# Cached keys and values regrouped per batch in HBM, with keys loaded already turned

## The chip, the cores and the metric

The kernel runs on one core of a Trainium2 chip. TensorE (PE) multiplies, VectorE (DVE), ScalarE (ACT) and GpSimd (POOL) do the work on elements, SyncE (SP) issues most of the transfers, and sixteen DMA engines carry them. The metric is the device time of one execution in microseconds (us), the median of several.

## The reference, cut to what matters

Eight batches of 128 tokens, width 512, pass through four residual layers: x = x + layer(x). Layers 0, 1 and 3 are dense products with low-rank adapters. Layer 2 is attention over a paged cache, and it takes nearly all the time:

```python
q = rope(rmsnorm(x @ Wq.T))            # 32 heads of 128
k, v = rope(rmsnorm(x @ Wk.T)), x @ Wv.T   # 8 key-value heads
kc = k_cache[block_table]              # 64 pages of 32 tokens, 16 pages for each batch: 512 keys
vc = v_cache[block_table]
scores = einsum(q, concat(kc, k)) * SCALE     # 512 cached + 128 new keys
scores = where(valid, scores, -1e30)          # cache_seqlens for each batch
out = softmax(scores) @ concat(vc, v) @ Wo.T
```

All arithmetic is float32. The kernel gets that from products of parts: each operand is split into a high and a low part, and three products (high·high, high·low, low·high) are added.

## The kernel before

Attention runs in 64 steps, one for each pair of key-value head (group) and batch: n = 8 · group + batch. A step has four query heads. Weights of a group come in eight pieces of 640 columns, one a step, nine steps ahead. The steps are pipelined by hand: while step n is scored, step n+1 is projected and its keys prepared, step n-1 has its probabilities transposed and multiplied with the values, and step n-2 goes through the output projection. Each engine has its own order of work, written out in a function `step(i)`, and waits on counting semaphores for what it needs (`wait_ge`). Ahead of step 1 stands a hand-made opening (`beginning()`), which interleaves layers 0 and 1 for all batches (`slot(k)`, k from 0 to 7) with the first two attention steps; behind step 62 stands an ending that interleaves layer 3.

How cached keys and values come in, in the kernel before:

- The host joins keys and values into rows of 2 · 128 numbers (1 KB), one row for each group, page and token.
- POOL computes a list of rows, `key_rows` (`find_key_rows`, L641). In each step `gather_kv(ahead)` waits until the buffer is free, copies four columns of the list (L162) and issues four indirect DMAs (L165) of 128 rows each into `KV[:, half, t, :]`, with one key on each partition.
- PE transposes the four 128x128 blocks of keys into PSUM (`k_transpose`, L1383, into `turn_bank`), between `score(now, 3)` and `o_project(before, 3)`.
- ACT copies that bank into the high part `KTP[:, half, 0, 0:512]` (`kT`, L730), and DVE subtracts to get the low part (`kT`, L1016), late in the step.
- `turn_bank` is then used for the turned queries: `q_transpose` (L1390) waits for `q_roped` and for `kT_split`, the end of that subtraction.
- Values stay as they are: ACT's `v_high_part` (L745) and DVE's `v_low_part` (L1066).

Other lines that are spoken of below: `mask_max` (L1035) adds the mask to a head's scores and finds their maximum, and `score(now, h+1)` waits for it; `negative_max` (L1044) makes the bias of the exponential from two small SBUF operands; `pT` (ACT L765, DVE L1054) splits transposed probabilities, which PE makes at L1428; `o` (DVE L1058) splits the output; `split_piece` on POOL (L154) makes the low part of a weight piece after ACT's `w_high_part` (L749); `rope_sums` (L506, L507) and `norms` (L523, L526) run on POOL for the step ahead; `normalise` is POOL's L531; `store_x` (L394) and `load_x` (L362) are SP's transfers of the split activations. In the opening, `high_first_piece` (ACT L904) and `split_first_piece` (POOL L154) split the first group's eight pieces, `find_angles` (POOL L586 to L599) prepares the rotation angles, ACT makes sines of them (L924, L925), and `make_tables` (POOL L627) the tables.

## Time and profile before

| | us |
|---|---|
| median of 3 runs (lowest, highest) | 1269.89 (1267.75, 1271.65) |
| the profiled execution, device time | 1270.77 |
| its span, first to last instruction | 1268.9 |

| engine | busy us | share of the span |
|---|---|---|
| PE matmul | 1246.5 | 98% |
| DVE | 1013.0 | 80% |
| POOL | 855.1 | 67% |
| ACT | 756.2 | 60% |

The profiled execution lies 0.9 us above the median, and 1.9 us of its device time lie outside its span. A matmul in the trace is pipelined: its bar reaches over the start of the next one, so the length of its bar is not what it costs. What one costs on PE's path is the time from its start to the start of the next, and the chain of work (a view that follows what ended last back to the beginning) shows that time. A wait is shown as idle time ahead of an instruction, with the instruction that ended it; "issue" means that nothing in the profile accounts for it.

### The profile page before, as it was taken

The numbers are of one execution on the slowest core, as the hardware profiler recorded it, in microseconds if no ns is written. First come the engines' busy times: TensorE is split into PE (matmuls) and PEld (weight loads), VectorE is DVE, ScalarE is ACT, GpSimd is POOL, SyncE is SP. The second block draws the span as 40 slices with busy tenths as digits, with TensorE's granted clock in tenths as the row PEclk, the third lists the DMA queues.
The fourth block names the chain that finished last, engine by engine and source line by source line (L and its number), as shares of the span: only waits on it lengthen the run. The fifth ranks groups of instructions, "written<-read, shape, count | busy, mean of one in ns | idle before, by whom it ended". The sixth has DMA issues, their size and how long they took to land.

```text
span 1268.9 us, 28009 instructions
## 1 busy us (share of the span) xinstructions
PE 1246.5 (98%) x7388; PEld 1078.7 (85%) x7388; DVE 1013.0 (80%) x2225; ACT 756.2 (60%) x2012; POOL 855.1 (67%) x1109
## 2 busy tenths in 40 slices
PE   8899999999999999999999999999999999999998
PEld 6787888888888888888888888888888888888787
DVE  5466788888888888887888888888888888887742
ACT  3334666666666666666666666666666666666631
POOL 4776776677776677776677776677776677766621
PEclk9899999999999999999999999999999999999999
DMA  6424323223223223222223232223233223231101
GB/s 208 155 92 141 117 82 96 74 84 94 87 89 95 73 86 93 86 89 91 75 87 95 82 93 89 77 87 95 82 93 89 76 87 95 81 95 56 42 9 58
DMA packets 52302, 113.39 MB, mean 89 GB/s; under 512 B 10026, under 2 KB 20530, under 8 KB 52274
## 3 DMA queue, kind: packets, MB, share of 16 engines
q1 hardware_dynamic: 39410, 78.42, 18.6%
q0 software_dynamic: 12288, 33.57, 10.1%
q10 hardware_dynamic: 576, 1.05, 0.2%
q8 instruction: 14, 0.23, 0.1%
q14 instruction: 14, 0.11, 0.0%
HBM read 106.71 MB, written 6.30 MB: 89 GB/s over the span
## 4 chain that ended last, share of the span: by engine, by line
PE 88%; POOL 4%; DVE 2%; issue 2%; SPq 1%; DMA 1%; ACT 1%; POOLq 0%; ACTq 0%; DVEq 0%
PE SP L73 11%; PE SP L75 11%; PE SP L74 11%; PE PP L1428 10%; PE MB L75 7%; PE MB L74 7%; PE MB L73 7%; PE MA L73 6%; PE MA L75 6%; PE MA L74 6%; PE SP L1390 3%; PE SP L1383 2%; POOL WL L154 1%; DMA tabs<-in_W 1%; PE MB L1398 1%
## 5 line engine op out<-in xcount | busy, mean ns | idle before, releaser
L165 POOL DMA_INDIRECT KV<-in_kv_cache,rows x256 | 253.7, 991 | 112.1 <-issue 61.8
L765 ACT ACTIVATE PH<-PP 128x512 fp32r<-128x512 f32 x320 | 190.2, 596 | 203.5 <-PE MA L75 105.4
L531 POOL TENSOR_SCALAR S<-S,rinv 128x640 f32<-128x640 f32 x256 | 205.5, 803 | 133.6 <-DVE rinv L1050 133.5
L754 ACT ACTIVATE S<-S,nbias,rstd 128x640 f32<-128x640 f32 x256 | 234.7, 917 | 10.4 <-DVE nbias L1044 10.4
L1035 DVE CUSTOM_DVE_ANT_0 S<-SP,mask 128x640 f32<-128x640 f32 x256 | 209.3, 818 | 29.3 <-PE SP L75 21.2
L1054 DVE TENSOR_TENSOR PL<-PP,PH 128x512 fp32r<-128x512 f32 x320 | 217.9, 681 | 17.9 <-ACT PH L765 11.6
L1044 DVE SCALAR_TENSOR_TENSOR nbias<-mx,rstd 128x1 f32<-128x1 f32 x256 | 188.8, 738 | 2.6
L1428 PEld LDWEIGHTS PP<-ident,S 128*128 128x128 f32 x1280 | 156.1, 141 | 36.7 <-DVE PL L1054 2.4
L1428 PE MATMUL PP<-ident,S 128*128 128x128 f32 x1280 | 182.2, 273 | 1.8 <-DVE PL L1054 1.8
L73 PE MATMUL SP<-KTP,QTP 128*128 128x320 f32 x512 | 169.4, 331 | 1.9 <-DVE QTP L1021 1.3
L74 PE MATMUL SP<-KTP,QTP 128*128 128x320 f32 x512 | 158.8, 310 | 0.0
L75 PE MATMUL SP<-KTP,QTP 128*128 128x320 f32 x512 | 158.7, 310 | 0.0
L73 PE MATMUL MA<-PH,VH 128*128 128x512 f32 x320 | 142.1, 444 | 0.5 <-DVE PL L1054 0.3
L75 PE MATMUL MA<-PH,VL 128*128 128x512 f32 x320 | 126.3, 395 | 0.0
L74 PE MATMUL MA<-PL,VH 128*128 128x512 f32 x320 | 125.1, 391 | 0.0
L73 PE MATMUL SP<-WH,X 128*128 (+1 forms) x272 | 113.2, 416 | 0.0
L75 PE MATMUL SP<-WH,X 128*128 (+1 forms) x272 | 107.7, 396 | 0.0
L154 POOL TENSOR_TENSOR WL<-Wraw,WH 128x640 f32 (+1 forms) x63 | 97.9, 1554 | 14.0 <-ACT WH L904 7.6
L74 PE MATMUL SP<-WL,X 128*128 (+1 forms) x272 | 106.7, 392 | 0.0
L73 PE MATMUL MB<-WH,OH 128*128 (+1 forms) x256 | 106.3, 415 | 0.0
L73 PEld LDWEIGHTS SP<-KTP,QTP 128*128 128x128 f32 x512 | 96.7, 189 | 8.8 <-DVE QTP L1021 1.9
L74 PEld LDWEIGHTS SP<-KTP,QTP 128*128 128x128 f32 x512 | 97.0, 189 | 5.9
(211 smaller groups left out, 2959.2 us busy)
## 6 DMA issues: line engine op xcount, KB each, us to landing
X<-x_parts SPq DMA_DIRECT2D x64, 512.0 KB, 4.0
Wraw<-in_W SPq DMA_DIRECT2D x63, 320.0 KB, 3.3
mask<-mask_rows SPq DMA_DIRECT2D x64, 128.0 KB, 3.3
KV<-in_kv_cache,rows POOLq DMA_INDIRECT x256
x_parts<-KTP SPq DMA_DIRECT2D x12, 256.0 KB, 2.3
out<-resid SPq DMA_DIRECT2D x8, 256.0 KB, 2.0
tabs<-in_W SPq DMA_DIRECT2D x6, 320.0 KB, 7.3
tabs<-in_W SPq DMA_DIRECT2D x6, 256.0 KB, 5.5
```

Of the source, the lines that this page charges most:

```text
L73: pe.matmul(out, lhs[0], rhs[0], start=start, stop=False)
L74: pe.matmul(out, lhs[0], rhs[1], start=False, stop=False)
L75: return pe.matmul(out, lhs[1], rhs[0], start=False, stop=stop)
L154: return nc.gpsimd.tensor_tensor(lo, src, f32(hi), ALU.subtract)
L165: pool.indirect_dma_start(v["KV"][:, half, t, :], None, v["kv_cache"], bass.IndirectOffsetOnAxis(ap=v["rows"][:, half, t:t + 1], axis=0))\
L531: pool.tensor_scalar(S[:, j.half, h, :], S[:, j.half, h, :], rinv[:, j.half, h:h + 1], 1.0, ALU.mult, ALU.mult).then_inc(probs, 1)
L754: act.activation(s, s, ACT.Exp, bias=nbias[:, j.half, h:h + 1], scale=rstd[:, j.half, h:h + 1], accum_out=rsum[:, j.half, h:h + 1]).then_i ...
L765: act.activation(P_parts(t)[0], pT_banks[t % 2], ACT.Copy).then_inc(p_high, 1)
L1035: dve.tensor_tensor_reduce(out=halves(S[:, j.half, h, :]), in0=halves(score_bank)[:, :, 0:NK // 2], in1=halves(mask[:, j.half, :]), scale=1.0,
L1044: dve.scalar_tensor_tensor(out=nbias[:, j.half, h:h + 1], in0=mx[:, j.half, h:h + 1], scalar=-1.0, in1=rstd[:, j.half, h:h + 1], op0=ALU.m ...
L1054: dve.tensor_tensor(P_parts(t)[1], pT_banks[t % 2], f32(P_parts(t)[0]), ALU.subtract).then_inc(p_split, 1)
L1428: last = pe.transpose(pT_banks[t % 2][:, h * T:(h + 1) * T], S[:, j.half, h, t * P:(t + 1) * P], ident[:, :])
```

## The change

The host now stores the cache by group and eighth. A row of the new input `kv_chunks` belongs to one group, one eighth and one page, and is 4 KB: sixteen of the 128 components of the keys, turned so that 32 tokens lie side by side (2 KB), and four of the 32 tokens' values (2 KB). For each step POOL gathers one chunk: 128 rows, one for each of the 8 · 16 pages in the block table, by one indirect DMA. SP stores the two halves of the chunk into two arrays in HBM, `kT_pages` and `v_pages`, which are ordered by group, batch and page. After eight such chunks a group is complete, and SP loads the keys of a step turned, with the component on the partition (`load_kT`: 128 x 16 runs of 32 numbers, 128 bytes each), and the values in runs of 512 bytes (`load_v`). The gather runs 11 steps ahead (`LEAD`).

PE's key transposes are gone. ACT and DVE split the keys straight from SBUF (`KR`), at the start of the step rather than late in it. `q_transpose` waits no more for `kT_split`. On POOL the piece split moves to the head of the step and the norms ahead of `normalise(now, 0)`; on ACT `q_squares` moves ahead of `pT(last, 3)`. In the opening POOL's order is new: `find_angles` comes first, twelve gathers are spread among the splits, and ACT splits the first pieces one slot later.

```diff
-def gather(pool, v, j, half, rows_copied, kv_loaded):
-
-    pool.tensor_copy(v["rows"][:, half, :], v["key_rows"][:, bass.ds(j * KCT, KCT)]).then_inc(rows_copied, 1)
-    wait_apart(pool, rows_copied, j + 1, v["passed"])
-    for t in range(KCT):
-        pool.indirect_dma_start(v["KV"][:, half, t, :], None, v["kv_cache"],
-                                bass.IndirectOffsetOnAxis(ap=v["rows"][:, half, t:t + 1], axis=0))\
-            .then_inc(kv_loaded[half], 16)
...
+            def store_chunk(j):
+                at, count = home_of(j.n)
+                sp.wait_ge(gathered[at], 16 * count)
+                for i, pages_of in enumerate((kT_pages, v_pages)):
+                    to = pages_of[bass.ds(j.group, 1), :, bass.ds(j.batch * HALF, HALF)]
+                    sp.dma_start(to.rearrange("g p n -> (g p) n"), bounce[at][:, i * HALF:(i + 1) * HALF])\
+                        .then_inc(chunk_stored[at], 16)
...
+            def load_kT(j):
+                stored_for(j)
+                ge(sp, kT_split, j.n - 1)
+                sp.dma_start(KR[:, j.half, :].rearrange("p (t k) -> p t k", t=NPP),
+                             kT_pages[bass.ds(j.group, 1), bass.ds(j.batch * NPP, NPP), :]
+                             .rearrange("g t (d k) -> d (g t) k", d=D)).then_inc(kT_in[j.half], 16)
+
+            def load_v(j):
+                if j.fixed and j.n < 2:
+                    sp.wait_ge(*((hT_done, B) if j.n else (tabs_done, 4)))
+                stored_for(j)
+                ge(sp, v_split, j.n - 1)
+                sp.dma_start(VR[:, j.half, 0:KCT, :], v_pages[bass.ds(j.group, 1), bass.ds(j.batch * NPP, NPP), :]
+                             .rearrange("g (t a) (k d) -> (a k) (g t) d", t=KCT, k=PSIZE)).then_inc(v_in[j.half], 16)
+
             def step(i):
                 if 0 <= i.c < N_IT - PEELED or not i.fixed:
                     ge(sp, w_split, i.n + 1)
                     load_piece(i.n + AHEAD)
+                if i.at(1).exists:
+                    load_v(i.at(1))
+                if i.at(2).exists:
+                    load_kT(i.at(2))
                 if i.at(3).exists:
                     load_x(i.at(3))
+                if 0 <= i.c < N_IT - PEELED or not i.fixed:
+                    store_chunk(i.at(LEAD))
                 if i.at(2).exists:
                     load_mask(i.at(2))
...
+            def gather_chunk(j):
+                at, count = home_of(j.n)
...
+                    column = rows[:, j.half:j.half + 1]
+                    pool.tensor_copy(column, chunk_rows[:, bass.ds(j.n, 1)]).then_inc(rows_copied, 1)
+                    wait_apart(pool, rows_copied, j.n - LEAD - PEELED + 1, passed)
+                if not j.fixed:
+                    wait_apart(pool, chunk_stored[at], 32 * (count - 1), passed)
...
+                pool.indirect_dma_start(bounce[at], None, v["kv_chunks"], bass.IndirectOffsetOnAxis(ap=column, axis=0))\
+                    .then_inc(gathered[at], 16)
...
             def step(i):
                 now, ahead = i, i.at(1)
-                if ahead.exists and (i.c != 0 or not i.fixed):
-                    gather_kv(ahead)
+                if 0 <= i.c < N_IT - PEELED or not i.fixed:
+                    gather_chunk(i.at(LEAD))
+                    split_piece(i.n + AHEAD, i.n + 2)
                 if ahead.exists:
                     k_rope_sums(ahead)
                     q_rope_sums(ahead)
+                    norms(ahead)
                 if now.exists:
                     normalise(now, 0)
-                    if 0 <= i.c < N_IT - PEELED or not i.fixed:
-                        split_piece(i.n + AHEAD, i.n + 2)
-                if ahead.exists:
-                    norms(ahead)
...
             def beginning():
...
+                list_rows()
+                find_angles()
+                for i in range(6):
+                    if i % 3 == 0:
+                        gather_chunk(Step(0, i // 3 * 2))
+                        gather_chunk(Step(0, i // 3 * 2 + 1))
                     split_first_piece(i)
                 split_adapters(1)
-                find_key_rows()
                 make_masks()
-                for i in range(3, 6):
-                    split_first_piece(i)
-                find_angles()
+                gather_chunk(Step(0, 4))
+                gather_chunk(Step(0, 5))
                 split_first_piece(6)
                 make_tables()
+                gather_chunk(Step(0, 8))
                 split_first_piece(7)
+                gather_chunk(Step(0, 9))
...
             def step(i):
+                if ahead.exists:
+                    kT(ahead)
                 if before.exists:
                     o(before)
...
                     pT(last, 2)
-                    pT(last, 3)
                 if ahead.exists:
                     q_squares(ahead)
-                    kT(ahead)
+                if last.exists:
+                    pT(last, 3)
...
             def kT(j):
                 dve.wait_ge(kT_high, j.n + 1)
-                dve.tensor_tensor(KTP[:, j.half, 1, 0:L], turn_bank, f32(KTP[:, j.half, 0, 0:L]), ALU.subtract)\
+                dve.tensor_tensor(KTP[:, j.half, 1, 0:L], KR[:, j.half, :], f32(KTP[:, j.half, 0, 0:L]), ALU.subtract)\
                     .then_inc(kT_split, 1)
...
             def step(i):
                     mask_max(now, 0)
+                if ahead.exists:
+                    kT(ahead)
                 if before.exists:
                     o(before)
...
                     inverse(now, 1)
-                if ahead.exists:
-                    kT(ahead)
...
             def q_transpose(j):
                 pe.wait_ge(q_roped, j.n + 1)
-                pe.wait_ge(kT_split, j.n + 1)
...
                 if now.exists:
                     score(now, 3)
-                if ahead.exists:
-                    k_transpose(ahead)
                 if before.exists:
                     o_project(before, 3)
```

`home_of(s)` gives the buffer of a chunk and how many chunks that buffer has held: the first eight alternate between `chunk` and `KR`, all later ones use `chunk` alone, so that each later gather waits until the chunk before it has been stored. `stored_for(j)` waits until the eight chunks of the group are stored.

## Rows read from the trace of the kernel before

**Rows 1.** Page, span and part 1: busy time of each engine.

```profile
span 1268.9 us, 28009 instructions
PE 1246.5 (98%) x7388; PEld 1078.7 (85%) x7388; DVE 1013.0 (80%) x2225; ACT 756.2 (60%) x2012; POOL 855.1 (67%) x1109
```

**Rows 2.** Chain that ended last, whole run: shares of the span by line.

```profile
by line: PE SP L73 11.1%; PE SP L75 11.1%; PE SP L74 11.0%; PE PP L1428 10.4%; PE MB L75 6.8%; PE MB L74 6.8%; PE MB L73 6.8%; PE MA L73 5.8%; PE MA L75 5.8%; PE MA L74 5.7%; PE SP L1390 2.8%; PE SP L1383 2.1%; issue 1.9%; POOL WL L154 1.1%
```

**Rows 3.** Busy time by stretch (PE, PEld, DVE, ACT, POOL; clock; DMA share; GB/s): 61 steps.

```profile
144.60:1199.90 1055.30, 1053.42 (x6332) 916.47 (x6330) 896.97 (x1952) 676.78 (x1827) 743.14 (x972) 1.00 0.28 85
```

**Rows 4.** Chain that ended last, one step: start us, us on the chain, what.

```profile
604.76 0.44 PE SP L1383 x4
...
605.90 0.44 PE PP L1428 x4
...
607.73 0.63 PE SP L1390 x4
```

**Rows 5.** Timeline around `q_transpose`: start us, us, engine, line, tiles [idle before].

```profile
606.91 0.67 DVE L1016 TENSOR_TENSOR KTP<-SP,KTP 128x512 fp32r<-128x512 f32 x1
...
607.70 0.42 PEld L1390 LDWEIGHTS SP<-ident,roped 128*128 128x128 f32 x4 [0.41 <-issue]
```

**Rows 6.** Waits of PE's weight loads, whole run: us in total, times, longest.

```profile
PEld SP L1390 <- issue: 22.0, 57, 0.5
```

**Rows 7.** Timeline of DVE, the step that begins at 611.1 us.

```profile
612.34 0.82 DVE L1035 CUSTOM_DVE_ANT_0 S<-SP,mask 128x640 f32<-128x640 f32 x1
...
613.69 0.15 DVE L1044 SCALAR_TENSOR_TENSOR nbias<-mx,rstd 128x1 f32<-128x1 f32 x1
...
614.79 0.82 DVE L1035 CUSTOM_DVE_ANT_0 S<-SP,mask 128x640 f32<-128x640 f32 x1 [0.15 <-PE SP L75]
...
616.21 0.49 DVE L990 TENSOR_TENSOR rt<-MB,tabs 128x128 f32<-128x128 f32 x2 [0.58 <-PE MB L75]
...
619.88 2.80 DVE L1044 SCALAR_TENSOR_TENSOR nbias<-mx,rstd 128x1 f32<-128x1 f32 x1
```

**Rows 8.** Timeline of ACT, the same step: the high part of a piece.

```profile
613.81 0.73 ACT L749 ACTIVATE WH<-Wraw 128x640 f32 x1
```

**Rows 9.** Timeline of PE, the same step.

```profile
616.54 0.60 PE L1428 MATMUL PP<-ident,S 128*128 128x128 f32 x4
616.89 0.39 PE L73 MATMUL SP<-KTP,QTP 128*128 128x320 f32 x1
```

**Rows 10.** Timeline of POOL, the same step: the low part of a piece.

```profile
621.12 1.55 POOL L154 TENSOR_TENSOR WL<-Wraw,WH 128x640 f32 x1
```

**Rows 11.** Page, part 5: POOL's gathers (out<-in xcount; busy, mean ns; idle before).

```profile
L165 POOL DMA_INDIRECT KV<-in_kv_cache,rows x256 | 253.7, 991 | 112.1 <-issue 61.8
```

**Rows 12.** Timeline of SP, the same step: when `load_x` is issued.

```profile
616.91 0.33 SPq L362 DMA_DIRECT2D X<-x_parts  x1
```

**Rows 13.** Page, part 3: DMA queues (packets, MB, share of 16 engines).

```profile
q1 hardware_dynamic: 39410, 78.42, 18.6%
q0 software_dynamic: 12288, 33.57, 10.1%
```

**Rows 14.** DMA queues, 1181.2 to 1186.6 us: only short rows, of 256 and 512 bytes.

```profile
DMA packets 673, 0.21 MB, mean 38 GB/s; under 512 B 480, under 2 KB 672, under 8 KB 672
...
q1 hardware_dynamic: 672, 0.20, 15.0%
```

**Rows 15.** Page, part 6: DMA issues (KB each, median us from issue to landing).

```profile
x_parts<-KTP SPq DMA_DIRECT2D x12, 256.0 KB, 2.3
```

**Rows 16.** Timeline of ACT in the opening: first piece.

```profile
35.82 2.34 ACT L904 ACTIVATE WH<-tabs 128x640 fp32r<-128x640 f32 x3 [8.23 <-DMA tabs<-in_W]
```

**Rows 17.** Timeline of PE in the opening.

```profile
39.59 0.47 PE L73 MATMUL PP<-QTP,PH 128*128 128x128 f32 x1 [4.64 <-DVE QTP L1253]
```

**Rows 18.** Busy time by stretch, columns as in rows 3: the opening after that wait.

```profile
40.00:48.00 8.00, 8.00 (x31) 7.01 (x31) 4.04 (x11) 3.80 (x8) 7.13 (x15) 0.61 0.34 97
```

**Rows 19.** Timeline of POOL in the opening: the last tables.

```profile
81.06 2.51 POOL L627 TENSOR_TENSOR tabs<-rt,KV 128x512 f32<-128x512 f32 x2
```

More of the change, by code:

```diff
@@ L52 @@
 PEELED = 4
+NCH = 8
+CD, CK = D // NCH, PSIZE // NCH
+HALF = CD * PSIZE
+LEAD = 11
 WARM = 28
@@ L80, in f32, with build @@
     return ap.bitcast(FP32)
-def build(nc, x, xT, W, a1, b1, a3, b3, bcat0, bias3, kv_cache, table, q_w, k_w, inv_freq, ids, out):
+def build(nc, x, xT, W, a1, b1, a3, b3, bcat0, bias3, kv_chunks, pages, q_w, k_w, inv_freq, ids, out):
     ctx = ExitStack()
@@ L101, in build @@
         select = sb("select", [P, 2, B])
-        key_rows = sb("key_rows", [P, N_IT * KCT], U32)
-        rows = sb("rows", [P, 2, KCT], U32)
-        biasb = sb("biasb", [P, DM])
+        chunk_rows = sb("chunk_rows", [P, N_IT + LEAD], U32)
+        rows = sb("rows", [P, 2], U32)
+        chunk = sb("chunk", [P, 2 * HALF])
         neg_half = sb("neg_half", [P, 8])
@@ L298, in program @@
     slot, batch_in_side, batch_no = (early[:, 1, 64 + 16 * i:64 + 16 * i + n] for i, n in enumerate((2, B, B)))
-    pos, tokno, key_in_page = (early[:, 2, 16 * i:16 * i + B] for i in range(3))
-    pages_i = early[:, 3, 0:B * KCT].bitcast(I32)
-    pages, first_rows = (early[:, 4, 32 * i:32 * i + B * KCT] for i in range(2))
+    pos, tokno = (early[:, 2, 16 * i:16 * i + B] for i in range(2))
+    pages_i, pages = early[:, 2, 32:33].bitcast(I32), early[:, 2, 33:34]
+    first_rows = early[:, 3, 0:N_IT + LEAD]
     enum, lang_bias = rt2[:, 512:512 + B * E], roped[:, 512:512 + B * E]
@@ L310, in program, with home_of, v_tile @@
     row_of = [0, 1, 2, 2, 3, 4, 4, 4]
-    def kv_tile(j):
-        return KV[:, j.half, :, :]
+    bounce = chunk[:, :], KR[:, :, :].rearrange("p a n -> p (a n)")
+    def home_of(s):
+        if isinstance(s, int) and s < NCH:
+            return s % 2, s // 2 + 1
+        return 0, s - (NCH // 2 - 1)
+    def v_tile(j):
+        return VR[:, j.half, :, :]
     def batch_row(j):
@@ L431, in beginning @@
                 load_rows(2)
-                for q in range(P // PSIZE):
-                    sp.dma_start(pages_i[q * PSIZE:(q + 1) * PSIZE, :], v["table"][q, :].partition_broadcast(PSIZE))\
-                        .then_inc(pages_in, 16)
+                sp.dma_start(pages_i, v["pages"]).then_inc(pages_in, 16)
                 sp.dma_start(lengths_i[:, :], v["ids"][2 * B:3 * B].rearrange("(p a) -> p a", a=1)).then_inc(lens_in, 16)
@@ L452, in beginning @@
                         load_piece(NPIECE)
+                    for s in range(2 * k - 2, 2 * k):
+                        if 0 < k < 5:
+                            store_chunk(Step(0, s))
+                    if k == 4:
+                        load_kT(Step(0, 0))
+                        load_kT(Step(0, 1))
+                        load_v(Step(0, 0))
+                        store_chunk(Step(0, NCH))
+                    if k == 5:
+                        store_chunk(Step(0, NCH + 1))
                     store_x(k)
@@ L465, in beginning @@
                 load_x(Step(0, 2))
+                store_chunk(Step(0, NCH + 2))
                 store_x(B - 2)
+                load_v(Step(0, 1))
+                load_kT(Step(0, 2))
                 sp.wait_ge(w_split, 1)
@@ L1374, in kv_project, with q_transpose @@
                 last.then_inc(kv_proj, 1)
-            def k_transpose(j):
-                pe.wait_ge(kv_loaded[j.half], 16 * KCT * (j.pair + 1))
+            def q_transpose(j):
+                pe.wait_ge(q_roped, j.n + 1)
                 if j.at(-1).exists:
@@ L1381, in k_transpose @@
                     pe.wait_ge(added, B - 1)
-                for t in range(KCT):
-                    last = pe.transpose(turn_bank[:, t * P:(t + 1) * P], kv_tile(j)[:, t, 0:D], ident[:, :])
-                last.then_inc(kT_done, 1)
-            def q_transpose(j):
-                pe.wait_ge(q_roped, j.n + 1)
-                pe.wait_ge(kT_split, j.n + 1)
                 for h in range(REP):
@@ L1688, in slot @@
                     times_b0(k)
-                    k_transpose(Step(0, 0))
                     times_w1(k - 1, range(KC))
@@ L1725, in beginning @@
                 times_w1(B - 1, range(KC // 2))
-                k_transpose(second)
                 score(first, 3)
```

134 lines of the change are left out of this document (75 added, 59 removed).

## The prediction

> **What bounds the kernel now.** I read the page's first part, and then the chain that ended last. PE is busy for 98% of the span [rows 1], and nearly every entry of the chain is a PE line [rows 2]; the two lines of interest are `k_transpose`, L1383, with 2.1% and `q_transpose`, L1390, with 2.8%. The table by stretch shows 61 steps alike: 1055.3 us, so 17.30 us a step, with PE at the full clock and idle for 1.9 us in all [rows 3]. In the same stretch DVE has 14.7 us of work a step, POOL 12.2, ACT 11.1, and the DMA engines are 28% busy. So a step lasts as long as PE's instructions take to issue, and only what leaves PE's queue, or a wait in it, shortens it.
>
> **Part 1, the key transposes.** In the chain of one step the four of them take 0.44 us, the same as the four of L1428 behind them [rows 4]. With 62 steps outside the opening that is 27.3 us. The chain's shares say 2.1% of 1268.9, 26.6 us for all 64. I take 27.3.
>
> **Part 2, the wait of the query transposes.** They are four transposes of the same size, but the chain gives them 0.63 us [rows 4], 0.19 more. The timeline says why: DVE's L1016 ends at 606.91 + 0.67 = 607.58, and L1390 begins at 607.70, after an idle time that the profile puts down to "issue" [rows 5]; `q_transpose` waits for `kT_split`, which is that instruction. It happens 57 times [rows 6]. The shares of the whole run give (2.8 - 2.1)% of 1268.9 over 64 steps, 0.14 us each [rows 2]. Between 0.14 and 0.19 I take 0.16, for 57 steps 9.1 us. The change takes this wait away, since the keys are split early in the step. Nothing stands close behind it: `q_roped` is made by POOL ahead of `normalise(now, 0)`, and POOL now issues one gather in place of four: each takes 0.99 us and stands behind 0.44 us of idle time (112.1 / 256) [rows 11], so it reaches the rotation sums some 4 us earlier in its own queue.
>
> **Part 3, the split of the keys, moved.** ACT's copy goes to the head of the step. ACT has 6 us of idle time a step, and the copy has waited for no PE work since the transposes are gone: nothing. DVE's subtraction, 0.67 us [rows 5] and 0.60 from start to start, is put between `mask_max(now, 0)`, which starts at 612.34, and `o(before)`. Queued behind it are `negative_max(0)`, `pT(last, 0)` and `mask_max(now, 1)`. DVE sat idle for 0.15 us ahead of `mask_max(now, 1)` and for 0.58 us ahead of the keys' rotation at 616.21 [rows 7], 0.73 in all, so it is on time again at 616.21. Before that, PE wants `pT(last, 0)` for L1428 at 616.54 and `mask_max(now, 1)` for `score(now, 2)` at 616.89 [rows 9]. The latter ends at 614.79 + 0.82 = 615.61 today and some 0.45 later after the change, 0.8 us ahead of PE. The cover is there, and it costs nothing. Without it, each us is a us of the step.
>
> Both inputs of that subtraction now lie in SBUF; before, one lay in PSUM. What that can cost is seen at L1044, an instruction on 128 numbers with two SBUF operands: 0.15 us in one place and 2.80 in another [rows 7], and there it ended when POOL's L154 ended, at 621.12 + 1.55 = 622.67 [rows 10]. The Trainium skill says it as a rule ("SBUF — State Buffer", "Who interferes with whom"): a DVE instruction with two SBUF inputs contends with a GpSimd instruction that reads SBUF. By that rule the trace agrees. In the new order POOL has only its index copy and its gather at that time; L1044 at 613.69 ran beside such a gather in 0.15 us. So 0.67 us stands. POOL's piece split, moved forward, can start only after ACT's L749, 613.81 + 0.73 = 614.54 [rows 8], while `negative_max(0)` moves to 613.69 + 0.60 = 614.29: 0.25 us ahead. That is a narrow margin, and it is a rival below. The 2.80 us stall should shrink, but DVE doesn't bound PE there, so that is worth nothing in time.
>
> **Part 4, the transfers.** Nothing like a 128-byte run is in the trace. A step uses (18.6 + 10.1)% of 17.30 = 5.0 us of each DMA engine now [rows 13]. The gather moves the same bytes. New are 256 runs of 2 KB for the stores: at 18.6% · 16 · 1268.9 / 39410 = 96 ns a packet [rows 13], that is 256 / 16 · 96 = 1.5 us. Then 512 runs of 512 bytes for values and 2048 of 128 bytes for keys, 160 for each engine. Lower bound: where only 256- and 512-byte rows moved, in 5.4 us, 672 packets took 15.0% of 16 engines, 13.0 us [rows 14]; 96 of them only signal (16 for each of six transfers), so 576 at 22.5 ns: 3.6 us for 160. Upper bound: 96 ns each, 15.4 us. I take the lower end, since the rows there are the nearest in size: 10.1 us of the new step of 16.7 us. The upper end, 21.9 us, is a rival. The order of waits holds: in step n SP can issue `load_kT(n+2)` as soon as `v_split` of step n-1 is done, early in the step, and ACT wants it at the head of step n+1, some 15 us later. The store of a chunk is issued behind `load_x`, 5.8 us into the step [rows 12], lands in about 2.3 us [rows 15], and POOL's next gather stands at the head of the next step: some 8 us of cover. Behind them in SP's queue are only `load_x` and `load_mask` for two and three steps ahead. Cost: nothing.
>
> The Trainium skill speaks against such loads ("DMA: Bandwidth & Descriptors", "Rules for kernel authors"): under the goal of a transpose during DMA it sets the hardware transpose against a plain DMA with a rearranged access pattern, with a 19-fold difference. No run here shows that figure; here the host has turned the keys already, and runs of 32 numbers stay whole.
>
> **Part 5, the opening.** Today ACT's order has the first pieces' split ahead of the next slot, and ACT waits 8.23 us for their load [rows 16]. PE pays 4.64 us of idle time for it [rows 17], and the clock granted in the 8 us behind it is 0.61 of full [rows 18], a loss of 3.1 us against 1.00. The change puts that split one slot later: at most 7.7 us. Against that, POOL issues twelve gathers instead of eight, and each of the later ones waits for a store that SP makes between its own waits. With four gathers more at 1.43 us, 5.7 us, POOL's tables would end no earlier than today's 81.06 + 2.51 = 83.57 [rows 19], but they have some 10 us before the first step wants them. SP holds `store_x(4)` behind a chunk's store. From both sides: +7.7 us, and -5 if POOL's gathers fall on the path. I take a gain of 5.
>
> **Sum.** 27.3 + 9.1 + 5 = 41.4 us. From the profiled execution, 1270.8 us (0.9 above the median): 1229.4, say 1229 us. A step would last 17.30 - 0.44 - 0.16 = 16.70 us.
>
> **Rivals.** (a) The opening gives nothing or costs 5 us, and the query transposes find another wait: 1270.8 - 27.3 = 1243.5, with 5 on top 1249. For it: the gathers and stores wait for each other there. Against: PE had work queued in that part. (b) DVE loses the 0.25 us. If `negative_max(0)` starts after POOL's piece split, it waits until 614.54 + 1.55 = 616.09; `pT(last, 0)` and `mask_max(now, 1)` follow with 0.15 + 0.60 + 0.82, until 617.66, against 616.89 wanted: 0.8 us a step, for 62 steps 50 us. 1229 + 50 = 1279, slower than before. It decides as soon as the key subtraction starts 0.25 us later than I put it. (c) The short runs cost the engines more. Time is lost once 5.0 + 1.5 + 160 · t is over 16.7, so from t = 64 ns; at 96 ns the step is 21.9 us, and 1270.8 + 62 · 4.6 = 1556. The skill's rule above would be this case, at a higher price still. For it: nothing so short is in the trace. Against: rows of 256 bytes at 22.5 ns. (d) The change doesn't do what it says: the chain through the high and low parts, not the transposes, sets the step, and it stays at 17.3: 1271. Against it: the chain of a step holds PE alone.
>
> **How the numbers follow.** The forecast has 0.70. Its own range is 1220 to 1240: 1226.6 with the opening's 7.7 at its best and 1233.3 if the wait in part 2 was worth 0.14 us and the opening 2, with some us for what a profile's bars don't show. (a) has 0.13, (b) 0.07, (c) 0.06, (d) 0.04. The range of 8 in 10 reaches over (a) and leaves out (b), (c) and (d): 1216 to 1256. About 0.3% is what a measurement of this kernel can tell from no change. Faster by more: 0.83; within: 0.05; slower: 0.12, most of it (b) and (c).
>
> **What would show it.** Right: no L1383; L1390 on the chain with 0.44 us like L1428; 16.7 us a step; PE still without idle time; a DMA share near 10.1 / 16.7 = 0.6. Wrong by (b): L1044 lengthened just ahead of the first PL of a step, and L73 on PE idle behind mx. Wrong by (c): ACT's KTP<-KR idle behind a DMA, and a DMA share near 1. Wrong in part 5: the first steps begin no earlier than today.

## The result, and the profile after

The changed kernel takes 1238.97 us (median of 4 runs, 1237.63 to 1241.9) against 1270.02 before (4 runs, 1267.75 to 1271.65): a ratio of 0.976, interval 0.9736 to 0.9783. 1229 us were forecast, so the time lies inside the forecast's own range (1220 to 1240), 1 us from its slow end, and 10 us above the number. All traces below are of single executions; that of the changed kernel took 1241.9 us, 2.9 above its median, and that of the kernel before 1270.8, 0.8 above.

The page's span and part 1, and the main part's row by stretch (columns as in rows 3):

```profile
span 1240.1 us, 28239 instructions
...
PE 1215.9 (98%) x7132; PEld 1062.7 (86%) x7132; DVE 900.2 (73%) x2225; ACT 748.8 (60%) x2012; POOL 735.6 (59%) x905
```

```profile
150.40:1169.50 1019.10, 1018.51 (x6087) 895.83 (x6086) 779.05 (x1951) 668.63 (x1826) 624.39 (x782) 1.00 0.50 148
```

It answers to rows 1 and 3. The 61 steps take 1019.1 us in place of 1055.3, 16.71 us each in place of 17.30: 36.2 us saved. PE is idle for 0.6 us in all of them, so a step is still as long as PE's instructions take to issue. The DMA share has gone from 0.28 to 0.50.

The chain that ended last, one step (it answers to rows 4):

```profile
608.25 0.44 PE PP L1496 x4
...
612.36 0.44 PE PP L1496 x4
...
614.18 0.44 PE SP L1458 x4
```

L1496 is L1428 of before and L1458 is `q_transpose`, L1390 of before. The key transposes are gone, and the query transposes cost 0.44 us, not 0.63.

The DMA queues in the main part, before and then after (packets, MB, share of 16 engines):

```profile
q1 hardware_dynamic: 27136, 58.01, 16.4%
q0 software_dynamic: 11712, 32.00, 11.7%
```

```profile
q1 hardware_dynamic: 199648, 120.42, 41.7%
q0 software_dynamic: 8352, 30.41, 8.7%
```

SP's queue (q1) takes (41.7% x 1019.1 - 16.4% x 1055.3) x 16 / 61 = 66 us of engine time more in a step. With the prediction's 96 ns for a packet of 2 KB, the 256 of the stores are 25 us. The other 41.5 us go to 2560 short runs, 16 ns each: an estimate, and a mean over 2048 runs of 128 bytes and 512 of 512 bytes, which no run takes apart.

What was saved in the steps didn't all arrive. The span shrank by 28.8 us, not 36.2: the main part begins at 150.4 us, where it began at 144.6, and the end behind it takes 70.6 us, 1.6 more. So the opening, from which 5 us were to be gained, lost 5.8 in the profiled execution. The table gives the starts of PE's transposes `transpose_h` (L1627 before, L1693 after), of those behind 31 us the first, second, fourth, fifth and sixth, and of the first four of new keys, `kn_transpose` (L1398, L1466), in us:

| | h, 1st | 2nd | 4th | 5th | 6th | new key 0 | 1 | 2 | 3 |
|---|---|---|---|---|---|---|---|---|---|
| before | 31.5 | 50.1 | 71.4 | 82.8 | 95.3 | 107.2 | 122.6 | 140.7 | 157.8 |
| after | 31.6 | 42.2 | 65.2 | 79.5 | 91.6 | 104.4 | 124.9 | 146.4 | 163.2 |
| ahead by | 0 | 7.9 | 6.2 | 3.3 | 3.7 | 2.8 | -2.3 | -5.7 | -5.4 |

The lead of 7.9 us is there at the second h, and is used up further on. Two of the places, in the timelines of DVE and of ACT, first in the kernel before:

```profile
112.28 0.82 DVE L1035 CUSTOM_DVE_ANT_0 S<-SP,mask 128x640 f32<-128x640 f32 x1 [1.54 <-PE SP L75]
...
130.73 0.74 ACT L749 ACTIVATE WH<-Wraw 128x640 fp32r<-128x640 f32 x1 [3.35 <-DMA Wraw<-in_W]
```

In the changed kernel the first waits for the mask and no more for PE, and the second waits 2.8 us longer:

```profile
111.06 0.82 DVE L1110 CUSTOM_DVE_ANT_0 S<-SP,mask 128x640 f32<-128x640 f32 x1 [4.23 <-DMA mask<-mask_rows]
...
136.83 0.74 ACT L822 ACTIVATE WH<-Wraw 128x640 fp32r<-128x640 f32 x1 [6.17 <-DMA Wraw<-in_W]
```

and what SP issued ahead of those two transfers:

```profile
104.34 0.34 SPq L385 DMA_DIRECT2D kT_pages<-chunk  x1
104.73 0.43 SPq L385 DMA_DIRECT2D v_pages<-chunk  x1
105.21 0.94 SPq L440 DMA_DIRECT2D x_parts<-KTP  x2
106.19 1.24 SPq L377 DMA_DIRECT2D mask<-mask_rows  x2
...
128.58 0.34 SPq L385 DMA_DIRECT2D kT_pages<-chunk  x1
128.97 0.43 SPq L385 DMA_DIRECT2D v_pages<-chunk  x1
...
131.03 0.64 SPq L363 DMA_DIRECT2D Wraw<-in_W  x1
```

The masks and a weight piece stand behind a chunk's store, which waits for POOL's gather. That gather waits for the store before it (3.71 us at 107.37 in POOL's timeline), or stands behind other work in POOL's own order, as the one at 124.46 does.

### The profile page after: what moved, and what is told of

It reads as the page before. It is cut to its first block, busy times and chain, and to the rows that moved or that the text cites. A ratio compares the mean times of both kernels' runs of the same rounds, so it can differ in the third digit from the quotient of the medians.

```text
span 1240.1 us, 28239 instructions
## 1 busy us (share of the span) xinstructions
PE 1215.9 (98%) x7132; PEld 1062.7 (86%) x7132; DVE 900.2 (73%) x2225; ACT 748.8 (60%) x2012; POOL 735.6 (59%) x905
## 4 chain that ended last, share of the span: by engine, by line
PE 89%; DMA 3%; POOL 3%; DVE 2%; issue 1%; SPq 1%; ACT 0%; ACTq 0%; POOLq 0%; DVEq 0%
PE SP L77 12%; PE SP L78 12%; PE SP L79 12%; PE PP L1496 11%; PE MB L77 7%; PE MB L79 7%; PE MB L78 7%; PE MA L77 6%; PE MA L78 6%; PE MA L79 6%; PE SP L1458 2%; DMA chunk<-in_kv_chunks,chunk_rows 1%; POOL WL L161 1%; PE MB L1466 1%; DMA Wraw<-in_W 0%
## 5 line engine op out<-in xcount | busy, mean ns | idle before, releaser
L1110 DVE CUSTOM_DVE_ANT_0 S<-SP,mask 128x640 f32<-128x640 f32 x256 | 209.4, 818 | 83.2 <-PE SP L79 71.2
L1496 PEld LDWEIGHTS PP<-ident,S 128*128 128x128 f32 x1280 | 156.6, 142 | 41.7 <-DVE PL L1129 5.2
L1496 PE MATMUL PP<-ident,S 128*128 128x128 f32 x1280 | 182.7, 274 | 6.3 <-DVE PL L1129 4.6
L77 PE MATMUL SP<-KTP,QTP 128*128 128x320 f32 x512 | 170.5, 333 | 4.1 <-DVE mx L1110 3.5
L577 POOL TENSOR_TENSOR roped<-rt 128x64 f32<-128x64 f32 (+1 forms) x128 | 68.1, 532 | 129.8 <-DVE rt L1065 129.8
L77 PE MATMUL MA<-PH,VH 128*128 128x512 f32 x320 | 142.6, 446 | 0.5 <-DVE PL L1129 0.4
L569 POOL DMA_INDIRECT chunk<-in_kv_chunks,rows x56 | 84.1, 1502 | 56.0 <-POOL rows L563 56.0
L77 PE MATMUL SP<-WH,X 128*128 (+1 forms) x272 | 113.2, 416 | 0.0
L77 PEld LDWEIGHTS SP<-KTP,QTP 128*128 128x128 f32 x512 | 97.4, 190 | 11.2 <-DVE mx L1110 3.9
L79 PE MATMUL MB<-WH,OL 128*128 (+1 forms) x256 | 101.6, 397 | 0.0
```

Source lines behind the costliest of these rows:

```text
L77: pe.matmul(out, lhs[0], rhs[0], start=start, stop=False)
L79: return pe.matmul(out, lhs[1], rhs[0], start=False, stop=stop)
L569: pool.indirect_dma_start(bounce[at], None, v["kv_chunks"], bass.IndirectOffsetOnAxis(ap=column, axis=0))\
L577: pool.tensor_tensor(o[:, :, 0:H], a[:, :, 0:H], b[:, :, H:D], ALU.subtract)
L1110: dve.tensor_tensor_reduce(out=halves(S[:, j.half, h, :]), in0=halves(score_bank)[:, :, 0:NK // 2], in1=halves(mask[:, j.half, :]), scale=1.0,
L1496: last = pe.transpose(pT_banks[t % 2][:, h * T:(h + 1) * T], S[:, j.half, h, t * P:(t + 1) * P], ident[:, :])
```

## The experiments

### Is it PE's time? Four transposes put back

```diff
+            def four_transposes(j):
+                pe.wait_ge(qT_split, j.n)
+                for t in range(KCT):
+                    pe.transpose(turn_bank[:, t * P:(t + 1) * P], ident[:, :], ident[:, :])
...
                     score(now, 3)
+                if ahead.exists:
+                    four_transposes(ahead)
```

> The changed kernel with four 128x128 transposes of the identity put back on TensorE where the key transposes stood; nothing reads what they make, and no wait on the keys' split comes with them. Theory (a step lasts as long as TensorE's instructions take to issue, so four transposes are worth 0.44 us a step, wherever the keys come from): the step goes from 16.71 to 17.15 us, 61 to 62 steps give 27 us, so 1239 + 27 = 1266 us, and TensorE has no idle time in the main part. Rival (what the change saved is the chain of transposes, copy and subtraction, not TensorE's time): 1239 to 1245 us.

Measured: 1265.19 us (1264.43 to 1267.05), ratio to before 0.9974 (0.9963 to 0.9985): 26.2 us above the changed kernel. The main part keeps PE without idle time:

```profile
150.00:1190.00 1040.00, 1040.00 (x6304) 918.07 (x6303) 773.71 (x1943) 665.46 (x1818) 623.41 (x779) 1.00 0.50 145
```

The four transposes are worth 26.2 / 61 = 0.43 us a step, with keys loaded turned and everything else new. The rival is out.

### Is the wait of the query transposes real? Another order in the kernel before

```diff
                     pT(last, 2)
+                    pT(last, 3)
                 if now.exists:
                     negative_max(now, 2)
-                if last.exists:
-                    pT(last, 3)
```

> The kernel before, with one exchange on VectorE: negative_max(now, 2), which stalls for up to 2.8 us beside GpSimd's piece split, is put behind pT(last, 3), so that the keys' subtraction behind them can end earlier against the query transposes. Theory (the query transposes lose 0.16 us a step to the wait for that subtraction, which the changed kernel has no more): if the exchange moves the subtraction's end ahead of TensorE, the 9 us of part 2 come back without any new transfer: 1270 - 9 = 1261 us. Rival 1 (the 0.19 us belongs to TensorE's own queue, not to the wait): 1270 us. Rival 2 (the stall only moves to another place in VectorE's queue, so that the subtraction ends as late as before): 1270 us too, and the timeline of VectorE tells the two rivals apart, by where the subtraction ends against the start of the query transposes.

Measured: 1260.71 us (1259.19 to 1261.35), ratio 0.993 (0.9917 to 0.9944), 8.3 us less than the kernel before, which took 1269.02 beside it. DVE's timeline, the chain, and the wait of rows 6 as it is now:

```profile
616.46 1.58 DVE L1044 SCALAR_TENSOR_TENSOR nbias<-mx,rstd 128x1 f32<-128x1 f32 x1
...
618.97 0.67 DVE L1016 TENSOR_TENSOR KTP<-SP,KTP 128x512 fp32r<-128x512 f32 x1
```

```profile
620.36 0.44 PE SP L1389 x4
```

```profile
PEld SP L1389 <- issue: 2.3, 4, 0.9
```

The stall is 1.58 us now, the subtraction ends at 619.64, and the transposes (from 620.20 in PE's timeline) wait no more: 4 waits are left of 57, 2.3 us of 22.0. From the transpose of new key 3 to that of the last key a step takes (1187.3 - 158.2) / 60 = 17.15 us, against (1198.0 - 157.8) / 60 = 17.34 before, 0.19 less, as in the chain of rows 4. So part 2's loss was that wait, and what made the subtraction late was the stall of `negative_max` beside POOL's piece split: two lines exchanged give 8 us, without any new layout.

### Rival (b): how near is the edge?

```diff
             def kT(j):
                 dve.wait_ge(kT_high, j.n + 1)
+                for a in again:
+                    dve.tensor_tensor(KTP[:, j.half, 1, 0:L], KR[:, j.half, :], f32(KTP[:, j.half, 0, 0:L]), ALU.subtract)\
+                        .then_inc(a, 1)
+                    dve.wait_ge(a, j.n + 1)
```

> The changed kernel with VectorE's subtraction for the keys done twice in a row, the second one behind the first one's end; what it writes is the same. In the changed kernel negative_max(now, 0) starts at 603.82 us and GpSimd's piece split at 604.40, so there are 0.58 us between them, and the extra subtraction costs 0.7 to 0.8. Theory of rival (b) (who comes second beside the piece split waits until its end): negative_max(0) waits until 604.40 + 1.57 = 605.97; pT(last, 0) and mask_max(now, 1) follow and end at about 607.4, and TensorE wants the latter at 606.43: 1.0 us a step, 1239 + 61 = 1300 us, and the longest idle time of TensorE in a step is ahead of the scores. Other theory (no such stall, the 0.75 us are only passed on): mask_max(now, 1) ends at about 606.1, still ahead of TensorE: 1239 to 1242 us.

(`again` holds one more semaphore.) Measured: 1311.38 us (1310.52 to 1312.91), ratio 1.0335 (1.0319 to 1.0351): slower than the kernel before, by one subtraction. DVE's timeline, POOL's, and the waits of PE's weight loads (us in total, times, longest):

```profile
615.33 0.69 DVE L1093 TENSOR_TENSOR KTP<-KR,KTP 128x512 fp32r<-128x512 f32 x1
616.05 0.69 DVE L1096 TENSOR_TENSOR KTP<-KR,KTP 128x512 fp32r<-128x512 f32 x1
616.66 0.68 DVE L1138 TENSOR_TENSOR OL<-MA,OH 128x512 fp32r<-128x512 f32 x1
617.26 1.43 DVE L1124 SCALAR_TENSOR_TENSOR nbias<-mx,rstd 128x1 f32<-128x1 f32 x1
```

```profile
617.12 1.56 POOL L161 TENSOR_TENSOR WL<-Wraw,WH 128x640 f32 x1
```

```profile
PEld PP L1501 <- DVE PL L1134: 52.6, 60, 3.7
PEld SP L77 <- DVE mx L1115: 21.5, 60, 2.7
```

POOL starts 0.14 us ahead of `negative_max(0)`, and DVE's instruction on 128 numbers ends with POOL's, at 618.69. PE's weight loads then wait for `pT` and for the maxima in every step, 74 us in all, against 9 in the changed kernel; a wait for "issue" at L77 into MB, 17 us in 56 steps, is new too. The time is 72 us longer. In the changed kernel the same two instructions, and the gather ahead of them, stand so:

```profile
603.82 0.15 DVE L1119 SCALAR_TENSOR_TENSOR nbias<-mx,rstd 128x1 f32<-128x1 f32 x1
```

```profile
602.77 1.51 POOL L569 DMA_INDIRECT chunk<-in_kv_chunks,rows  x1 [1.00 <-POOL rows L563]
604.40 1.57 POOL L161 TENSOR_TENSOR WL<-Wraw,WH 128x640 f32 x1
```

With 0.58 us of lead DVE's instruction takes 0.15 us, and is over before POOL starts. The Trainium skill has it so ("SBUF — State Buffer", "Who interferes with whom"): issue order decides who of DVE and GpSimd blocks the other. The traces agree; the last section has the other order, where POOL's instructions are the longer ones.

The next edit comes on top of that one, in GpSimd's step:

```diff
                     gather_chunk(i.at(LEAD))
-                    split_piece(i.n + AHEAD, i.n + 2)
...
                     normalise(now, 0)
+                    if 0 <= i.c < N_IT - PEELED or not i.fixed:
+                        split_piece(i.n + AHEAD, i.n + 2)
```

> The kernel of the run before with two subtractions a step (1311 us), with one thing more: GpSimd's piece split goes back behind normalise(now, 0), where the kernel before has it, far from negative_max(now, 0). VectorE's work is the same, the extra 0.75 us a step is still there. Theory (the 72 us are the stall of negative_max(0) beside the piece split, not the extra subtraction): negative_max(0) takes 0.15 us again, the step goes back to about 16.7 us, 1240 to 1246 us. Rival (VectorE simply has no 0.75 us to give at that point of the step): 1280 us or more. A stall beside the piece split is expected at another small VectorE instruction late in the step, and is expected to cost nothing there.

Measured: 1258.29 us (1256.87 to 1258.78), ratio 0.9899 (0.9884 to 0.9914). `negative_max(0)` takes 0.15 us again (612.09 in DVE's timeline), so 53 of the 72 us were the stall at that place. The theory missed the other 19 us. Late in the step stand two waits of PE's weight loads that the changed kernel doesn't have:

```profile
PEld MB L1472 <- DVE knew L1088: 15.4, 57, 0.3
PEld SP L77 <- issue: 11.8, 56, 0.3
```

Their cause was put to a run of its own: the same move of the split, with one subtraction as in the changed kernel.

> The changed kernel with GpSimd's piece split put back behind normalise(now, 0), and VectorE's keys' subtraction done once, as it should be. In the run before with the subtraction twice, negative_max(3) stalled for 1.19 us beside the split, the key's norm behind it ended 0.24 us late for TensorE's new-key transpose, 57 times, and another wait of 0.26 us stood behind that one: 19 us in all. Theory (the 19 us come from this stall late in the step, which follows 1 us of idle time of VectorE and so doesn't know of the extra subtraction): 1255 to 1258 us, and the move of the piece split, which the prediction costed at nothing, is what the change needs. Rival (the 19 us come from the extra subtraction): 1239 us.

Measured: 1246.93 us (1246.65 to 1247.28), ratio 0.9823 (0.981 to 0.9837), 8 us above the changed kernel. Neither side had it whole: the late split costs 8 us by itself, and the other 11 come only with the extra subtraction as well. Of the two waits only the second is there, with the same 11.8 us. `negative_max(3)` stalls for 1.00 us beside the late split, and the keys' norm behind it now ends at 616.64 + 0.57 = 617.21, just ahead of the weight load that wants it:

```profile
616.64 0.57 DVE L1087 TENSOR_SCALAR knew<-roped,rstd 128x128 f32<-128x128 f32 x1
```

```profile
617.26 0.14 PEld L1467 LDWEIGHTS MB<-ident,knew 128*128 128x128 f32 x1
617.57 0.19 PEld L77 LDWEIGHTS SP<-WH,X 128*128 128x128 f32 x1 [0.16 <-issue]
```

In the changed kernel that norm ends 0.88 us ahead (614.05 against 614.93). So the norm is the likely cause of the gap at L77, but the profile names none, and no run shows it.

### Rival (c): how short may the runs be?

```diff
-                sp.dma_start(KR[:, j.half, :].rearrange("p (t k) -> p t k", t=NPP),
+                for a in range(4):
+                    sp.dma_start(KR[:, j.half, :].rearrange("p (t a k) -> p a t k", t=NPP, k=8)[:, a],
...
-                             .rearrange("g t (d k) -> d (g t) k", d=D)).then_inc(kT_in[j.half], 16)
+                                 .rearrange("g t (d a k) -> d a (g t) k", d=D, k=8)[:, a])\
+                        .then_inc(kT_in[j.half], 16)
```

> The changed kernel with each load of keys made as four transfers, each of 2048 runs of 8 numbers (32 bytes), so 8192 short runs a step in place of 2048; the same bytes land in the same places. From the two traces a run of 128 bytes costs 16 ns of one DMA engine, 2.1 us a step for all sixteen together. Theory (the price is one for each run, not for its bytes, and stays hidden as long as a step's transfers are shorter than a step): 6144 runs more at 16 ns are 6.1 us, the DMA share of the main part goes from 0.50 to about 0.87, and the time stays at 1239 to 1243 us. Rival 1 (96 ns a run, the upper end of part 4): over 45 us a step, about 3000 us. Rival 2 (below 128 bytes the price goes with the bytes): the share stays near 0.5 and the time at 1239. Rival 3 (the engines have the time, but SyncE's queue is held up by so many runs, so that load_x or the chunk's store behind them comes late): 1250 us or more at a share below 0.9.

(ACT's wait for the load counts four transfers in place of one.) Measured: 1244.73 us (1242.84 to 1246.37), ratio 0.9804 (0.9789 to 0.9819). The queue in the main part:

```profile
q1 hardware_dynamic: 569974, 120.07, 60.7%
```

The queue's share rose by 19 points, where the theory had 37: (0.607 - 0.417) x 16 x 16.7 / 6144 = 8.3 ns for each further run, between one price for each run (16 ns) and none. The steps are still 16.7 us long and PE is not idle in them. The 5.8 us more are in the opening, where SP took 9.64 us to issue the first two steps' keys and PE reached its first new-key transpose at 112.5 us, not 104.4, and its fourth at 169.6, not 163.2.

The same in eight transfers of 4 numbers a run:

> The changed kernel with each load of keys made as eight transfers of 2048 runs of 4 numbers (16 bytes), 16384 short runs a step. With 8192 runs the DMA share of the main part was 0.70 against 0.50, so the 6144 runs more took 0.20 x 16.7 x 16 / 6144 = 8.7 ns each. Theory (such a price for each further run): 8192 more are 4.5 us, the share goes to 0.97, and the step is at the edge: 1245 to 1270 us. Rival 1 (the price halves again with the bytes): share near 0.83, 1245 us. Rival 2 (the queues of SyncE hold up the loads and stores behind them, although the engines have time): over 1300 us at a share below 0.95.

Measured: 1379.07 us (1374.93 to 1383.22), ratio 1.0853 (1.0821 to 1.0886). That is rival 2's time and share. The queue's row (200 to 1200 us, where all queues together have a share of 0.89), and the chain's shares by line (600 to 625 us):

```profile
q1 hardware_dynamic: 945478, 107.79, 80.1%
```

```profile
by line: SPq L400 51.2%; DMA v_pages<-chunk 18.0%; DMA kT_pages<-chunk 12.7%; SPq L371 9.2%; issue 6.8%; SPq L385 3.8%; SPq L382 0.3%; SPq L64 0.1%
```

Most of the chain is SP's queue, with 13.37 us in the timeline for one step's eight loads of keys (L400), and then the transfers of the chunk behind them, 31%. But the rival's other half, that the engines still have time, doesn't hold: a step now takes 18.7 us (from new key 3 to the last), and 0.89 of that is 16.6 us of each engine, all that a step of 16.7 us has. Nor is the time to issue SP's alone: a single load of 2048 runs is issued in 0.38 us in the changed kernel's main part, the second of these eight in 3.39 us. Whether SP or the engines behind it set that pace no run takes apart.

### The opening: what is late, and in whose queue

Masks first (SP):

```diff
                     if k == 5:
+                        sp.wait_ge(mask_stored, 16)
+                        load_mask(Step(0, 0))
+                        load_mask(Step(0, 1))
                         store_chunk(Step(0, NCH + 1))
...
-                sp.wait_ge(mask_stored, 16)
-                load_mask(Step(0, 0))
-                load_mask(Step(0, 1))
                 load_x(Step(0, 2))
```

> The changed kernel with one exchange on SyncE's queue in the opening: the masks of steps 0 and 1 are loaded ahead of the store of chunk 9, not behind it and behind the last store of x. Theory (the 5.2 us that the opening loses between 104 and 125 us are VectorE's 4.23 us of waiting for the mask at 111 us, and the low clock behind it): 1239 - 4 = 1235 us, and the idle time ahead of VectorE's first mask_max falls from 4.2 us to under 1. Rival (the next late thing, a weight piece or the key loads, takes its place): 1239 us, with the first full step beginning no earlier than 150.4 us.

Measured: 1235.3 us (1233.46 to 1236.46), ratio 0.9732 (0.9718 to 0.9745). The groups of DVE from 100 to 112 us:

```profile
L1110 DVE CUSTOM_DVE_ANT_0 S<-SP,mask 128x640 f32<-128x640 f32 x2 | 1.6, 825 | 1.7 <-PE SP L79 1.7
```

DVE waits for PE only. From the first new-key transpose to the second PE takes 15.4 us (103.95 to 119.37), not 20.5; it was 15.3 in the kernel before.

Weight piece first (SP):

```diff
                     load_piece(i.n + AHEAD)
+                if i.fixed and i.n == 1:
+                    store_chunk(Step(0, LEAD))
...
-                store_chunk(Step(0, LEAD))
                 store_x(B - 1)
```

> The changed kernel with the store of chunk 11 moved on SyncE's queue from the end of the opening to behind the load of the weight piece in step 1, so that this load, 5.8 us in landing, no longer stands behind a chunk's store. Theory (the 3.4 us lost between 125 and 146 us are ScalarE's 6.17 us of waiting for that piece): 1239 - 2.5 = 1236.5 us, and ScalarE's idle time ahead of that split falls to under 3 us. Rival (the load waits for bandwidth, whatever stands ahead of it in the queue): 1239 us.

Measured: 1233.89 us (1233.74 to 1235.48), ratio 0.9726 (0.9713 to 0.974). ACT's wait for the piece is 3.50 us, not 6.17, and PE takes 18.4 us from the second to the third new-key transpose, not 21.5; it was 18.1 in the kernel before. The gain is 5 us where 2.5 were expected, and where the rest of it comes from stays open.

Both exchanges, and as a third the stores of x in front as well:

```diff
+                    if k in (1, 2):
+                        store_x(k)
                     for s in range(2 * k - 2, 2 * k):
                         if 0 < k < 5:
                             store_chunk(Step(0, s))
                     if k == 4:
+                        store_x(k)
                         load_kT(Step(0, 0))
...
-                    store_x(k)
+                    if k not in (1, 2, 4):
+                        store_x(k)
```

> The changed kernel with three exchanges in SyncE's queue in the opening: the masks of steps 0 and 1 ahead of the store of chunk 9, the store of chunk 11 behind the load of step 1's weight piece, and the stores of x for batches 1, 2 and 4 ahead of the chunks' stores and the first key loads of their slots. Theory (the losses of the opening are waits for transfers that stand behind others in SyncE's queue, and add up): 1239 - 4 - 2 - 3 = 1230 us, TensorE reaches the fourth new-key transpose at about 154 us (163.2 in the changed kernel, 157.8 before). Rival (all of them end on one later bound, the weight piece or the clock): 1234 us, no better than either of the first two alone.

Measured: 1234.03 us (1233.79 to 1235.77), ratio 0.9726 (0.9713 to 0.9739): the rival's number. The two local gains are there (15.1 and 18.6 us between the transposes), but PE came later to the places before (the fourth h at 66.1 us and the first new key at 105.8, against 65.1 and 104.0 with the masks alone). Without the third exchange:

> The changed kernel with two of the three exchanges in SyncE's queue: the masks of steps 0 and 1 ahead of the store of chunk 9, and the store of chunk 11 behind the load of step 1's weight piece; the stores of x stay where the changed kernel has them. In the run with all three, TensorE came to its second new-key transpose 15.1 us after the first (20.5 in the changed kernel) and to its third 18.6 us after that (21.5), but reached the opening's fourth and fifth slot 1 us later than without the stores of x moved. Theory (the two local gains add up, and the third exchange cost a little): 1231 to 1233 us. Rival (their sum is already lost to the clock and the waits in between): 1234 us.

Measured: 1232.66 us (1230.51 to 1234.39), ratio 0.9698 (0.9685 to 0.9711), the fastest of all: 6 us under the changed kernel. So the third exchange gave nothing, and cost some 1 to 4 us.

The other side, ACT's split of the first pieces where it was before:

```diff
-                elif k in (2, 3):
+                elif k in (1, 2):
                     for i in range(3):
-                        high_first_piece(3 * k - 6 + i)
+                        high_first_piece(3 * k - 3 + i)
...
-                    high_first_piece(6 if k == 4 else 7)
+                    high_first_piece(6 if k == 3 else 7)
```

> The changed kernel with ScalarE's split of the first pieces put back one slot earlier, where it stood before; all else of the new opening stays. It tells what the one gain of part 5 is worth by itself. Theory 1 (gains and losses of the opening add up): the 7.9 us by which the changed kernel is ahead at 42 us are lost in full: 1239 + 8 = 1247 us. Theory 2 (behind that point the opening waits for transfers that come at the same time either way, so that the lead is used up by 104 us): 1239 to 1242 us.

Measured: 1238.88 us (1238.5 to 1239.76), ratio 0.9761 (0.9748 to 0.9774): no difference from the changed kernel. PE is behind at first (45.5 us for the second h, against 42.2), by 1.3 us at the sixth (92.9 against 91.6) and by 1.0 at the first new key (105.4 against 104.4), and ahead by the fourth new key (161.2 against 163.2). The one gain that part 5 rested on is worth nothing here; the waits for the mask and the piece stand behind it.

The clock shows the same. The stretch from 60 to 80 us in the changed kernel, and then in the one with the masks first, whose edit does nothing yet at that point:

```profile
60.00:80.00 20.00, 18.19 (x85) 15.29 (x83) 14.79 (x27) 4.65 (x11) 16.75 (x15) 0.83 0.78 274
```

```profile
60.00:80.00 20.00, 18.25 (x107) 15.37 (x105) 15.67 (x34) 5.41 (x13) 16.91 (x15) 1.00 0.79 280
```

In both PE was idle for about 1.5 us ahead of L1693 at 65 us; one was then granted less than the full clock and came to the fifth h 3.2 us later (79.5 against 76.3). At the first new key only 0.4 us of that are left (104.35 against 103.95). A lead gained before that place is used up there, whether it comes from ACT's order or from the clock.

## Why the prediction was right, and where it was wrong

- Bound: PE's issue time. Right; no PE idle time in the steps, and four transposes put back cost 26.2 us.
- Parts 1 and 2, 27.3 and 9.1 us: 36.4 forecast, 36.2 measured, a step of 16.70 against 16.71. Part 2's mechanism is shown by the exchange in the kernel before, 8.3 us.
- Part 3, the split moved at no cost: right in its sum. The lead of `negative_max(0)` over the piece split was 0.58 us in the trace (603.82 against 604.40), not 0.25. The price of losing it, 50 us in rival (b), was 72, of which 53 went with the split's place. Where it said that the stall of L1044 "is worth nothing in time", it missed: the stall was itself the cause of part 2's wait, and the split put back at its old place in the new order costs 8 us.
- Part 4, hidden: right. 16 ns a run, under the lower end of 22.5 that was taken, and a share of 0.50 where 0.6 was forecast. Rival (c)'s bound was put on the engines alone; with runs of 16 bytes SP's queue and the engines reach it together. The Trainium skill's 19-fold difference for transposes by plain loads ("DMA: Bandwidth & Descriptors", "Rules for kernel authors") shows in no run: none loads by the hardware transpose, and with the plain loads the changed kernel is 2.4% faster than with PE's transposes.
- Part 5 is the step that failed. It took a gain of 5 us between +7.7 and -5; the opening lost 5.8 in the profiled execution, and the prediction's own sign of it, first steps that begin no earlier, is there. The gain of 7.7 was there at 42 us (7.9), and taking it away cost nothing (1238.88). The loss was at the masks and at a weight piece in SP's queue, and moving those two brought 6 us back. The prediction named only `store_x(4)` of what stands behind the chunks' stores.

The sum in the profiled execution: 36.2 - 5.8 - 1.6 = 28.8 us of span, and 28.9 of device time, 1270.8 to 1241.9. 41.4 were forecast. By the medians 31.1 were saved, so what the opening and the ending lost is some 5 us as a rule and 7.4 in this execution. The ending's share is this execution's own: from the last new-key transpose to the end it takes 72.4 us in the changed kernel's trace (1167.7 to 1240.1), 70.9 in the kernel before, and 69.3 to 71.2 in the runs made from the changed kernel, that of 16 bytes apart.

That the time fell inside the range is in part luck. The prediction's two terms for it reach from 1226.7 to 1233.5 us (it has 1226.6 and 1233.3, a slip), and only the "some us" added to them reach to 1240. What came is the opening of rival (a) with the steps of the forecast: 1270.8 - 36.4 + 5 = 1239.4. No rival had the two together; (a) tied the opening's loss to another wait of the query transposes, which isn't there.

## What to carry to other kernels

In a step bound by one engine's issue time, price each of its instructions from start to start, and trust that sum; in a hand-made opening, follow the queue that issues the transfers line by line, since a new transfer that waits there holds all behind it, and a lead ahead of such a wait is worth nothing. Before adding work on VectorE, look for the small instruction with two SBUF inputs and at how long before GpSimd's long one it starts: 0.6 us of lead decided over 50 us in all. Short runs can be cheap as long as both the engines and the issuing queue have room in the step.

## What was not expected of the hardware

- A short run from HBM to SBUF took 16 ns of a DMA engine, as a mean over runs of 128 and 512 bytes; with those of 128 cut into four, it took 8.3 ns more for each further run. So bytes and packets both have a part.
- How long SP needs to issue a load depends on what stands ahead of it. In the main part one load of 2048 runs takes it 0.38 us; in the opening the first two together 4.07 us, and as four transfers each 9.64 us; eight transfers of 2048 runs in a step 13.37 us:

```profile
602.73 0.38 SPq L399 DMA_DIRECT2D KR<-kT_pages  x1
```

```profile
88.86 4.07 SPq L399 DMA_DIRECT2D KR<-kT_pages  x2
```

- POOL's one gather of 128 rows of 4 KB takes 1.50 us in the changed kernel's steps (the page's part 5), against 0.99 for one of 1 KB rows [rows 11]. The size of the rows is not the reason. The same gathers take 0.94 us into `KR` and 1.07 into `chunk` (medians) in the opening, and those of the steps 1.11 us in the run with the late split, where each starts ahead of DVE's subtraction of the keys. In the changed kernel it starts behind that subtraction, at 602.77, while DVE is at it until 603.30, and is longer by 0.40 us; no run moves the subtraction alone. POOL's copy ahead of it takes 0.81 us there, behind the start of DVE's `v_low_part`, and 0.18 us in the other run:

```profile
L569 POOL DMA_INDIRECT chunk<-in_kv_chunks,rows x56 | 84.1, 1502 | 56.0 <-POOL rows L563 56.0
```

```profile
602.61 0.69 DVE L1091 TENSOR_TENSOR KTP<-KR,KTP 128x512 fp32r<-128x512 f32 x1
```

```profile
604.26 1.11 POOL L569 DMA_INDIRECT chunk<-in_kv_chunks,rows  x1 [1.00 <-POOL rows L563]
```

- About the same idle time of PE at the same place, 1.5 to 1.7 us ahead of the fourth of these h transposes, was followed by a granted clock of 0.83 over 20 us in two of the traces (1.53 and 1.55 us idle) and by the full clock in five (1.48 to 1.67 us).
